# A hybrid block's attention mask moved into the stacked contraction, and the recurrence of a trip split in two

## The edit

The causal mask of `scores` for the second half of the queries is no longer a matmul of its own. Of the stacks' 128 partitions 99 were used; 26 more now hold powers of two in the keys' stack and their negatives in the queries' stack, so that the product of a later key with a query gets a large negative term. They are built once on POOL and copied into all four stacks by transfers, and the product runs over 125 rows. Since it also runs over the three rows of maxima, a small transfer zeroes those rows of the queries' stack for each batch. The first half of the queries keeps its mask matmul.

In a trip with a recurrence, the rotation in (`states_in`) goes behind the residual and moments of the second norm; the sum and the scan (`states`), the rotation out, the residual and the moments of the first feed-forward's norm go behind the parts of the maxima. On PE `output_map` goes from before the second norm's transposes to behind both projections, and the transposes of the first feed-forward's norm go from before the first `logits_t` to before the second. The transposed maxima use another PSUM bank, and ACT's first exponentials go ahead of its copy of those transposes.

```diff
+    MB, MHIGH, MLOW = 5, 23, 2
+    NM = -(-P // MB)
+    CX, CM = CR + 3, CR + 3 + NM
+    K_POW = [MHIGH - 60 + p * (MHIGH + MLOW) for p in range(MB)]
+    Q_POW = [MHIGH - p for p in K_POW]
...
+        later = sb("later", [NM, 2, T], BF16)
...
-        ST = 16 * (len(Q_PART) + len(K_PART))
+        ST = 16 * (len(Q_PART) + len(K_PART) + 1)
...
+            def mask_rows(odd, m):
+                sp.dma_start((q_st, k_st)[m][odd][CX:CM],
+                             later[:, m].unsqueeze(1).to_broadcast([NM, H, T])).then_inc(s_rows, 16)
+
+            def zero_rows(odd):
+
+                sp.dma_start(q_st[odd][CR:CX].rearrange("a h (u p) -> a (h u) p", p=P),
+                             later[0:CX - CR, 0, 0:P].unsqueeze(1).to_broadcast([CX - CR, H * TT, P])).then_inc(s_st, 16)
...
             def first_stacks():
                 sp.wait_ge(s_quant[2], NE // 2)
+                mask_rows(0, 0)
+                zero_rows(0)
...
             def stacks(q, odd):
 
+                zero_rows(odd)
...
+                sp.wait_ge(s_later, 1)
+                mask_rows(0, 1)
+                mask_rows(1, 0)
+                mask_rows(1, 1)
                 first_stacks()
...
+            def later_rows():
+
+                link(g.memset(later[:, :, :], 0.0))
+                for p in range(MB):
+                    for m, first, power in ((1, p + 1, 2.0 ** K_POW[p]), (0, p, -2.0 ** Q_POW[p])):
+                        ins = g.affine_select(out=later[:, m, P:T], in_=later[:, m, P:T], compare_op=ALU.is_ge,
+                                              fill=power, base=first - 1, pattern=[[-1, P]], channel_multiplier=MB)
+                    link(ins)
+                g.affine_select(out=later[:, 0, P:T], in_=later[:, 0, P:T], compare_op=ALU.is_ge, fill=0.0,
+                                base=MB - 1, pattern=[[-1, P]], channel_multiplier=MB).then_inc(s_later, 1)
...
             norm_rstd(1, 0)
+            later_rows()
...
@@ ACT, trip
                 tanh(1, b - 1, 1)
-                max_turned(b)
+                max_turned(b, ffn_side)
                 biased(b + 1, 0)
                 high(1, b - 1, 0)
                 biased(b + 1, 1)
+                exp(b, 0)
                 if rec:
                     copy_hT(1, b + 2)
-                exp(b, 0)
                 tanh(1, b - 1, 2)
...
@@ DVE, trip
                 row_max(b, 2)
-                if rec:
-                    states(b + 2)
                 dve.wait_ge(s_xbo, b + 1)
                 residual_halves(b + 1)
                 if rec:
-                    rotate_back(b + 2)
+                    states_in(b + 2)
                 normalise(2, b + 1, x2)
                 row_max(b, 3)
                 max_parts(b)
                 if rec:
+                    states(b + 2)
+                    rotate_back(b + 2)
+                hidden(1, b - 1, (0, 1))
+                if rec:
                     residual1(b + 2)
                     moments(1, b + 2, x1)
-                hidden(1, b - 1, (0, 1))
-                if rec:
-                    normalise(1, b + 2, x1)
                 hidden(1, b - 1, (2, 3))
                 part0(b + 1)
                 if rec:
+                    normalise(1, b + 2, x1)
                     low(1, b + 2)
...
@@ PE, scores
-                m2 = causal[:, :].unsqueeze(1).to_broadcast([P, 2, P])
-                for j in range(HG // 2):
-                    t_.matmul(dst[:, j, :].rearrange("p (h k) -> p h k", h=2)[:, :, P:T], ident_b[:, :], m2,
-                              start=True, stop=False, skip_group_check=True)
-                    for hh in range(2):
-                        hd = head(g, 2 * j + hh)
-                        ins = t_.matmul(dst[:, j, hh * T:(hh + 1) * T], q_st[odd][0:CR, hd, P:T], k_st[odd][0:CR, hd],
-                                        start=False, stop=(hh == 1), skip_group_check=True)
+                for hh in range(HG):
+                    hd = head(g, hh)
+                    ins = t_.matmul(dst[:, hh // 2, (hh % 2) * T:(hh % 2 + 1) * T], q_st[odd][0:CM, hd, P:T],
+                                    k_st[odd][0:CM, hd], start=True, stop=True)
...
@@ PE, trip
                 up_gate(1, b - 1, (1,))
-                if rec:
-                    output_map(b + 2)
                 transpose_norm(2, b + 1)
                 up_gate(1, b - 1, (2,))
                 pe.wait_ge(s_max, b * N2 + N2 - 1)
                 project(b + 1, 0)
-                if rec:
-                    pe.wait_ge(s_x1, b + 3)
-                turn_max(b)
+                turn_max(b, ffn_side)
                 project(b + 1, 1)
+                if rec:
+                    output_map(b + 2)
                 up_gate(1, b - 1, (3, 4))
-                if rec:
-                    pe.wait_ge(s_hi[2], b + 2)
-                    transpose_norm(1, b + 2)
                 pe.wait_ge(s_qkb, b * 2 + 4)
                 logits_t(b, 0, odd)
                 up_gate(1, b - 1, (5,))
+                if rec:
+                    pe.wait_ge(s_x1, b + 3)
+                    pe.wait_ge(s_ms, b + 1)
+                    transpose_norm(1, b + 2)
                 logits_t(b, 1, odd)
...
             pe.wait_ge(s_ones, 1)
+            pe.wait_ge(s_rows, 64)
             second_trip()
```

More of the change, by code:

```diff
@@ L227, in hybrid_block_kernel @@
         s_odd = sem("odd_ones_in")
+        s_later = sem("mask_rows_ready")
+        s_rows = sem("mask_rows_in")
         s_lt = sem("logits_t_done")
@@ L568, in biased, with max_turned @@
                 ins.then_inc(s_qkb, 1)
-            def max_turned(q):
+            def max_turned(q, src=att_side):
                 act.wait_ge(s_mt, q + 1)
-                a.copy(nmax_t[:, :], att_side[0:3 * H, 0:P].bitcast(BF16)).then_inc(s_ms, 1)
+                a.copy(nmax_t[:, :], src[0:3 * H, 0:P].bitcast(BF16)).then_inc(s_ms, 1)
             def exp(q, k):
@@ L755, in low, with states_in @@
                                 hT_hi[m][:, :, :], ALU.subtract).then_inc(s_lo[m], 1)
-            def states(q):
+            def states_in(q):
                 dve.wait_ge(s_bu, q + 1)
@@ L764, in states @@
                                        ALU.mult).then_inc(s_rot, 1)
+            def states(q):
+                lo = slice(0, 2 * NST)
                 dve.wait_ge(s_rot, q * 2 + 1)
@@ L776, in recurrence @@
             def recurrence(q):
+                states_in(q)
                 states(q)
@@ L1011, in first_trip @@
                 quantise(2, range(NE // 2))
+                states_in(1)
                 states(1)
@@ L1287, in scores, with turn_max @@
                 ins.then_inc(s_s, 1)
-            def turn_max(q):
+            def turn_max(q, out=att_side):
                 pe.wait_ge(s_mp, q * 4 + 4)
@@ L1292, in turn_max @@
                 for t in range(TT):
-                    ins = t_.transpose(att_side[0:3 * H, t * P // 2:(t + 1) * P // 2].bitcast(BF16),
+                    ins = t_.transpose(out[0:3 * H, t * P // 2:(t + 1) * P // 2].bitcast(BF16),
                                        nmax_p[:, t].rearrange("p a h -> p (a h)"), ident_b[:, :])
@@ L1452, in trip @@
                 project(b + 1, 0)
+                turn_max(b, ffn_side)
+                project(b + 1, 1)
                 if rec:
-                    pe.wait_ge(s_x1, b + 3)
-                turn_max(b)
-                project(b + 1, 1)
+                    output_map(b + 2)
                 up_gate(1, b - 1, (3, 4))
-                if rec:
-                    pe.wait_ge(s_hi[2], b + 2)
-                    transpose_norm(1, b + 2)
                 pe.wait_ge(s_qkb, b * 2 + 4)
```

## What the kernel has to compute

```python
# x: (8, 256, 256) float32; each of the 8 batches goes through four sublayers
x = x + lru(layernorm(x))        # diagonal complex recurrence, 32 states: Bu -> scan over t -> C h + D x
x = x + ffn(layernorm(x))        # ternary weights, silu(up) * gate, hidden 1024
x = x + attention(layernorm(x))  # 16 heads of 16, causal, softmax
x = x + ffn(layernorm(x))        # the same ffn weights

# recurrence, one step
new_re = A_re * h_re - A_im * h_im + bu_re
new_im = A_re * h_im + A_im * h_re + bu_im
# attention
logits = where(triu(ones, 1), -inf, q @ k.T / sqrt(16))
y = softmax(logits) @ v @ Wo.T + bo
```

## Where the time went without the edit

| | before |
|---|---|
| median of 3 runs | 411.98 us (411.38 to 413.39) |
| profiled execution, its own time | 412.73 us |
| its span in the trace | 411.0 us |
| PE busy | 378.5 us (92%) |
| PE weight loads busy | 286.0 us (70%) |
| DVE busy | 348.2 us (85%) |
| ACT busy | 175.8 us (43%) |
| POOL busy | 196.5 us (48%) |
| chain that ended last | PE 39%, DVE 32%, issue 11%, POOL 7%, ACT 5%, DMA 3% |

### Profiler output for the unedited kernel

How to read it: one execution, slowest core, us unless ns; L and a number is a source line. 1 busy time by engine, 2 the same in 40 slices (tenths; PEclk the granted TensorE clock), 3 DMA queues, 4 the chain that set the end, 5 groups by cost and what they waited for, 6 DMA issues and landing times.

```text
span 411.0 us, 8766 instructions
## 1 busy us (share of the span) xinstructions
PE 378.5 (92%) x3205; PEld 286.0 (70%) x3205; DVE 348.2 (85%) x691; ACT 175.8 (43%) x290; POOL 196.5 (48%) x256
## 2 busy tenths in 40 slices
PE   5898988788999999999999999999999989988987
PEld 2365666556876787768876887778776867565575
DVE  7889798968988998899998998899888865987655
ACT  3873151271339242743258133924274226603523
POOL 5217345165417752576418641776247332921623
PEclk9899999999999999999999999999999999999999
DMA  6900194077006410371009310660038001810000
GB/s 190 341 6 2 30 121 54 9 93 88 2 2 88 70 53 2 52 106 51 0 2 128 51 26 1 81 74 27 2 50 107 28 2 28 120 37 2 2 28 26
DMA packets 23092, 22.39 MB, mean 54 GB/s; under 512 B 2963, under 2 KB 22547, under 8 KB 23059
## 3 DMA queue, kind: packets, MB, share of 16 engines
q1 hardware_dynamic: 23062, 21.99, 31.0%
HBM read 7.08 MB, written 2.10 MB: 22 GB/s over the span
## 4 chain that ended last, share of the span: by engine, by line
PE 39%; DVE 32%; issue 11%; POOL 7%; ACT 5%; DMA 3%; SPq 1%; DVEq 0%; POOLq 0%; ACTq 0%
PE ffn_ps L1225 10%; PE ffn_side L1238 6%; DVE nmax L865 5%; PE att_ps L1250 4%; DVE nmax L868 4%; POOL pexp L436 4%; PE att_side L1342 3%; PE att_side L1329 3%; DVE up L795 3%; PE att_ps L1257 3%; DVE h L747 3%; DVE hid L800 2%; ACT pexp L581 2%; DMA k_even<-parts 2%; POOL hid_lo L418 2%
## 5 line engine op out<-in xcount | busy, mean ns | idle before, releaser
L418 POOL TENSOR_TENSOR hid_lo<-hid,hid_hi 128x512 f16<-128x512 f32 x63 | 74.0, 1177 | 77.4 <-ACT hid_hi L554 63.0
L549 ACT ACTIVATE th<-ffn_ps,k_tanh 128x512 f32<-128x512 f32 x64 | 44.4, 694 | 83.5 <-PE ffn_ps L1225 60.8
L436 POOL TENSOR_SCALAR_AFFINE_SELECT pexp<-pexp 128x512 f32<-128x512 f32 x64 | 53.7, 865 | 21.9 <-ACT pexp L581 21.9
L795 DVE SCALAR_TENSOR_TENSOR up<-th,ffn_ps 128x512 f32<-128x512 f32 x64 | 43.4, 678 | 16.6 <-ACT th L549 16.6
L554 ACT CAST hid_hi<-hid 128x512 f16<-128x512 f32 x60 | 37.6, 626 | 32.6 <-DVE hid L800 17.8
L581 ACT ACTIVATE pexp<-att_ps 128x1024 f32<-128x1024 f32 x64 | 48.9, 826 | 5.0 <-PE att_ps L1306 5.0
L800 DVE SCALAR_TENSOR_TENSOR hid<-up,ffn_ps 128x512 f32<-128x512 f32 x64 | 43.9, 686 | 6.2 <-PE ffn_ps L1225 2.1
L1238 PE MATMUL ffn_side<-wd_q,hid_hi 128*128 128x256 f16 x192 | 43.5, 273 | 1.9 <-DVE wd_q L984 1.5
L393 POOL TENSOR_SCALAR vs<-mv 128x2 f32<-128x2 f32 x32 | 6.5, 204 | 78.0 <-DVE mv L741 51.1
L1238 PE MATMUL ffn_side<-wd_q,hid_lo 128*128 128x256 f16 x192 | 43.4, 272 | 0.0
L865 DVE TENSOR_REDUCE nmax<-att_ps 128x4 f32<-128x1024 f32 x30 | 36.6, 1220 | 1.7 <-PE att_ps L1274 1.6
(11 more groups left out here) (222 smaller groups left out, 888.5 us busy)
## 6 DMA issues: line engine op xcount, KB each, us to landing
w_f<-parts SPq DMA_DIRECT2D x48, 128.0 KB, 4.7
q_even<-parts SPq DMA_DIRECT2D x24, 128.0 KB, 4.2
k_even<-parts SPq DMA_DIRECT2D x24, 128.0 KB, 5.3
xin<-in_x SPq DMA_DIRECT2D x8, 256.0 KB, 2.8
out<-x SPq DMA_DIRECT2D x7, 256.0 KB, 2.1
w_f<-in_w_up SPq DMA_DIRECT2D x1, 1024.0 KB, 8.3
w_f<-in_w_gate SPq DMA_DIRECT2D x1, 1024.0 KB, 10.5
w_f<-in_w_down SPq DMA_DIRECT2D x1, 1024.0 KB, 13.0
```

Of the source, the lines that this page charges most:

```text
L418: g.tensor_tensor(hid_lo[:, 2 * u:2 * u + 2], hid[:, u % 2], hid_hi[:, 2 * u:2 * u + 2], ALU.subtract).then_inc(s_hlo[f], 1)
L436: g.affine_select(out=blocks, in_=blocks, compare_op=ALU.is_ge, fill=0.0, base=0, pattern=[[0, HG], [1, P]], channel_multiplier=-1).then_i ...
L549: a.activation(th[:, u % 2], ffn_ps[2 * u % 3][:, :], ACT.Tanh, scale=k_tanh[:, 0:1]).then_inc(s_th[f], 1)
L795: v.scalar_tensor_tensor(up1[:, u % 2], th[:, u % 2], 1.0, ffn_ps[k % 3][:, :], ALU.add, ALU.mult).then_inc(s_up1[f], 1)
```

## Measured

Change in run time: +4.2%.

| | before | after |
|---|---|---|
| median | 411.81 us (4 runs, 411.38 to 413.39) | 429.90 us (4 runs, 427.57 to 431.62) |
| ratio, 95% interval | | 1.0418 (1.0376 to 1.0459) |
| span of the profiled execution | 411.0 us | 429.9 us |
| mean granted clock of PE | 0.996 | 0.980 |
| PE / DVE busy | 378.5 / 348.2 us | 380.1 / 356.1 us |

The change costs 18 us, 4.2%.

A forecast was written before the change was run, and what follows sets the result against it. PE was taken as nearest its limit, busy 43.74 of 44.60 us in a full trip. From 412 us, +3.5 for five full trips and -1 for the other three batches gave 414.5 us, range 408 to 418.5.

The forecast's parts named there:

- The step that was mis-sized: Second logits_t on PE: about 0.9 us wait behind the late transposes, a delay of about +0.7 us in each of five full trips, +3.5.
- The second half of the reasoning: Behind the second logits_t: PE and DVE are both dense from there, and the delay stays.
- ACT's tanh and second exponentials: On ACT: its copy of the late transposes holds up tanh and the second exponentials by up to 1 us.
- The last term of the sum: The other three batches, with no such order, give back about 0.3 us each, -1 us.
- the norm 3.85 us later: First feed-forward's norm on DVE: h moves from 211.95 to about 215.8 us, behind some 1.9 us more DVE work and part0.
- PE's saving would not survive: Mask matmuls on PE: about 0.88 us less work a trip, 7.0 us over eight batches, of which little survives.
- PE would wait over 1 us for the second norm: Before the second norm's transposes: without output_map (0.9 us) ahead, PE waits over 1 us, where the stage idled 0.63 us.
- the second norm would come about 0.8 us sooner: Second norm on DVE: its h, at 205.53 us before, comes about 0.8 us sooner.
- The strongest way to the other side: Later transposes absorbed by earlier first exponentials and DVE's idle time, PE collecting most of 0.88 us in seven trips: 407 us; faster 0.32.

## Afterwards

### Why the prediction failed on the size, with its sign right

The forecast was 414.5 us (408 to 418.5), slower by 2.5 us; measured were 429.9 us, slower by 18.

**The main cause.** The new order costs the time, not the mask rows: with the new order alone, the mask still from matmuls, the kernel took 427.5 us (one execution), with the mask rows alone, in the old order, 412.8, against 411.8 before. In the new order DVE does sum, scan and rotation out (2.05 us) and the first pieces of `hidden` ahead of the residual of the first feed-forward, and then waits 0.24 us more for `output_map`, which stands on PE behind both projections: the residual starts at 218.4 us, 4.5 us after the first cast of the maxima, where before it started 0.8 us after it. A cast of 1.51 us now stands between the residual and the norm as well, and the transposes of that norm stand ahead of the second `logits_t`. PE waited 1.46 to 1.92 us before them in each of five trips. Three variants of the changed kernel show the weight of this. With the same late norm but nothing held behind it (its transposes, ACT's copy and DVE's low part moved behind the second `logits_t`) the kernel took 419.9 us, and with only the norm moved ahead of the cast 421.3, against 427.2 where dummy matmuls in PE's wait kept the clock up: waiting in line behind the norm is 6 to 7 us of the loss. In a trip at full clock PE had 4.07 us without work, before 0.86.

**The step that was mis-sized: the second `logits_t`.** The prediction had it only 0.7 us later per trip (+3.5 us in five trips), out of a wait of about 0.9 us on PE before the late transposes, and from there nothing lost or won. That wait was 1.46 to 1.92 us. Measured from the first row maximum of the trip to the second `logits_t` and from there to the next first row maximum:

| | to the second logits_t | from there | trip |
|---|---|---|---|
| before | 24.91 (190.80 to 215.71) | 19.76 (to 235.47) | 44.67 |
| after, clock 1.00 | 27.56 (149.66 to 177.22) | 19.89 (to 197.11) | 47.45 |
| after, clock fallen | 27.77 (197.11 to 224.88) | 21.46 (to 246.34) | 49.23 |

The second half of the reasoning held: behind that point a delay is carried to the end of the trip unchanged (19.76 against 19.89 us). But the delay is 2.65 us and not 0.7, and at full clock the five trips lost 14.5 us and not 3.5 (236.98 us with the dummy matmuls, 222.47 before). In the long trip all of it arises behind the first `logits_t`, which started 22.80 us from the first row maximum, against 23.14 before, where the transposes stood ahead of it; then came the wait of 1.91 us. In the short trip PE waited 0.61 us for a transfer ahead of the first `logits_t` (23.58 us) and 1.46 us before the transposes. ACT's tanh and second exponentials, for which the forecast had a delay of up to 1 us, came 3.0 us later in a trip at full clock (the exponentials at 29.33 us from the first row maximum against 26.29). The last term of the sum, 1 us won outside these trips, held where the clock did: with the dummy matmuls that part of the span was 1.4 us shorter than before.

**What was missing in that step.** The forecast had the norm 3.85 us later (from 211.95 to about 215.8 us), with DVE's durations as in the kernel before, where this cast takes 0.69 us and the two norm instructions 0.73; it came 4.7 us later in the trip (25.87 us from the first row maximum against 21.15), and took longer itself. In the new place they run beside POOL's hid_lo and mask instructions and take 1.51 and 1.36 us: 1.45 us more per trip. In the trip without a recurrence, where the cast is not beside them, it takes 0.69 us in the changed kernel too (at 364.08 us). The Trainium skill, page "SBUF — State Buffer", section "Who interferes with whom", says that casts and tensor_scalar between SBUF operands can take a port pair which VectorE shares with GpSimd, and that whichever came first holds it for its whole instruction. The trace agrees with that rule roughly: the cast started at 221.54 while hid_lo ran from 221.35 to 222.50, and it ended at 223.05, 0.55 us after it, and the norm ended 0.15 us after POOL's two mask instructions (224.34 and 224.19). No run took POOL's work away, so the stretch is read from the trace and not isolated. Its weight can be seen all the same: moved ahead of the cast, the norm was stretched in its turn, to 1.76 us.

**The clock, which the prediction did not have.** In three of five trips PE's granted clock fell to half behind the waits of 1.21 and 1.91 us, and matmuls then started 0.21 us apart instead of 0.11; the mean granted clock of the nine microseconds from 222 us on was 0.62, and of those from 273 and from 321 us on 0.81. Dummy matmuls in the second wait kept the clock at 1.00 in all five trips and gave 427.2 us for 429.9. In the profiled executions it is 3 us in these trips, and another 1.6 us in the second trip, where one projection took 3.63 us in place of 1.99. So it is a surcharge of 3 to 5 us and not the main cause: with the new order and the mask matmuls kept, the clock stayed at 1.00, and the time was 427.5 us.

**What of it was right.** That PE's saving would not survive: PE lost 7.0 us of mask matmuls, and with the rows alone the five steps became only 0.9 us shorter, since PE met DVE's rec_o (waiting 0.69 us, 0.42 before) and POOL's hid_lo sooner. That PE would wait over 1 us for the second norm without `output_map` to do ahead of it: 1.21 us in each trip. That the second norm would come about 0.8 us sooner: 0.56 us, counted from the first row maximum (14.17 us against 14.73).

**The strongest way to the other side**, that the later transposes are absorbed and the kernel ends at 407 us, found nothing: even with nothing held behind the late transposes it took 419.9 us.

**What stays open.** Of the 8 us that the kernel with nothing behind the late norm still loses, 6.6 lie in the five steps. Its PE is without work for 2.65 us of a trip, where the kernel before had 0.86 us: 1.22 us before the second norm's transposes, where the kernel before waited 0.42 us for rec_o, 0.49 us in two waits before the late transposes, and 0.49 us later on for DVE's `up`. The wait before the second norm's transposes does not make these late, for they start 0.56 us earlier in the trip than before (14.64 us from the first row maximum against 15.20); it costs in that PE has `output_map` still to do behind the projections. How much of the 8 us is DVE's stretched work was not separated. The part of the scan's place stays open too: put back ahead of the second norm, with PE's order left as changed, it made the kernel slower still, 446.7 us, because DVE then stood 3.81 us before a result of `output_map`, which comes behind both projections on PE. No run moved the scan and `output_map` together.

### What to carry to other kernels

Before an instruction is moved back in one engine's order, follow the chain through the other engines to the next place where an engine must stop for it, and see what stands behind that place: here 0.88 us of work saved per trip met a wait of up to 1.9 us at the head of PE's busiest stretch. A piece of work that is ready while its engine would otherwise wait, such as `output_map` here, has a value as filler just where it stands: moved away, it left a wait of 1.21 us for one of 0.42, and PE was through with both projections and `output_map` 0.1 us later in the trip than before (21.05 us from the first row maximum against 20.95), although it had less mask work to do. Durations taken from the old place hold in the new one only if the neighbours on the other engines are the same.

### What the runs showed of the hardware

- The same order of instructions ran at full clock in some trips and partly at half in others. In the changed kernel the granted clock fell in the three trips with a wait of 1.91 us before the late transposes (steps of 49.23, 48.06 and 47.77 us) and stayed at 1.00 in the two where that wait was 1.74 and 1.46 us (steps of 47.45 us). The length of the wait does not decide it alone: in the new order with the mask matmuls kept, it was 1.91 us in four of five trips, and the clock stayed at 1.00 in all. In the second trip the same wait of 1.24 us was followed by a fall in three profiled kernels (the whole change, the mask rows alone, and the scan put back ahead of the second norm) and by none in three others.
- With waits of 3.0 us instead of 1.21 us before the second norm's transposes, in the kernel with the scan put back ahead of that norm, the first projection took 3.45 us in place of 1.99, with a granted clock of 0.53 in the three microseconds around it:

```profile
core 0: us, PE busy (x) PEld busy (x) DVE busy (x) ACT busy (x) POOL busy (x), PEclk, DMA share, GB/s
173.00:176.00 3.00, 3.00 (x8) 2.21 (x7) 2.26 (x7) 0.68 (x1) 0.00 (x0) 0.53 0.02 5
```
- A product over 125 rows took as long as one over 96: the four of a group ran from 208.61 to 209.05 us in the changed kernel, 0.11 us each, where two of before ran from 202.53 to 202.75.
- A DVE cast of 128x1024 took 0.69 us alone and 1.51 us with POOL at work beside it, in each of five trips.
